# Fused attention layer on 8 cores: the quantised weight pieces moved out of the last context part

**Profiler page.** One profiled execution on the slowest core, in us unless ns is written; L12 is line 12 of the kernel. 1 busy time (PEld: TensorE's weight loads), 2 busy tenths in 40 slices (PEclk: granted clock), 3 DMA queues, 4 the chain that ended last, 5 costly groups with the idle time before them and its releaser, 6 DMA issues. The chain is left out here.

```text
span 908.2 us, 14778 instructions; the slowest of 8 cores (902.6 to 908.2 us)
## 1 busy us (share of the span) xinstructions
PE 848.1 (93%) x4926; PEld 673.7 (74%) x4926; DVE 613.2 (68%) x1456; ACT 492.6 (54%) x1016; POOL 416.6 (46%) x478
## 2 busy tenths in 40 slices
PE   7979999999999999999999999999998898889897
PEld 6757687777786877777878777778676676668785
DVE  4765777887556877875668778756688787743433
ACT  3454378776323878753248787542576565621411
POOL 2356128984431388843313889333135444520012
PEclk9999999999999999999999999999999999999989
DMA  8626123233010222330103232301023322220730
GB/s 232 209 82 185 35 70 94 76 105 111 24 36 23 83 81 76 105 110 24 36 24 88 76 95 92 105 24 36 27 90 106 105 82 82 70 106 1 215 112 7
DMA packets 42203, 75.83 MB, mean 84 GB/s; under 512 B 4560, under 2 KB 16848, under 8 KB 41104
## 3 DMA queue, kind: packets, MB, share of 16 engines
q1 hardware_dynamic: 42128, 74.89, 27.1%
HBM read 64.26 MB, written 10.62 MB: 82 GB/s over the span
## 5 line engine op out<-in xcount | busy, mean ns | idle before, releaser
L609 PE MATMUL x_ps_s<-x_kT_hi,x_q 128*128 128x512 f32 x512 | 214.5, 423 | 10.0 <-DVE x_max_new L961 6.9
L976 DVE TENSOR_TENSOR x_pT_lo<-x_ps_pT,x_pT_hi 128x512 fp32r<-128x512 f32 x256 | 175.9, 687 | 69.4 <-ACT x_pT_hi L799 68.2
L799 ACT CAST x_pT_hi<-x_ps_pT 128x512 fp32r<-128x512 f32 x256 | 149.9, 586 | 133.1 <-PE x_ps_oT L634 124.0
L622 PE MATMUL x_ps_pT<-all_ident,all_p 128*128 128x128 f32 x1024 | 154.2, 273 | 3.2 <-DVE x_pT_lo L976 3.2
L622 PEld LDWEIGHTS x_ps_pT<-all_ident,all_p 128*128 128x128 f32 x1024 | 127.0, 141 | 38.0 <-DVE x_pT_lo L976 6.6
L784 ACT ACTIVATE all_p<-all_p,x_max_new 128x1024 f32<-128x1024 f32 x128 | 147.6, 1153 | 5.8 <-DVE x_max_new L961 5.7
L609 PEld LDWEIGHTS x_ps_s<-x_kT_hi,x_q 128*128 128x128 f32 x512 | 96.9, 189 | 38.1 <-DVE x_max_new L961 9.2
L634 PE MATMUL x_ps_oT<-x_pT_hi,x_v_hi 128*128 128x512 f32 x256 | 122.0, 476 | 2.4 <-ACT x_oT L805 2.4
L961 DVE CUSTOM_DVE_ANT_0 all_p<-x_ps_s,all_mask,x_max_mid 128x512 f32<-128x512 f32 x128 | 94.6, 743 | 14.2 <-PE x_ps_s L609 14.2
L634 PE MATMUL x_ps_oT<-x_pT_lo,x_v_hi 128*128 128x512 f32 x256 | 101.4, 396 | 0.0
L634 PE MATMUL x_ps_oT<-x_pT_hi,x_v_lo 128*128 128x512 f32 x256 | 101.1, 395 | 0.0
(11 more groups left out here) (224 smaller groups left out, 1685.6 us busy)
## 6 DMA issues: line engine op xcount, KB each, us to landing
x_q<-q_dram SPq DMA_DIRECT2D x30, 512.0 KB, 4.0
all_tw<-in_ffn_w SPq DMA_DIRECT2D x48, 256.0 KB, 2.9
x_c_in<-in_context SPq DMA_DIRECT2D x32, 256.0 KB, 3.1
ternary_dram<-x_tr SPq DMA_DIRECT2D x48, 128.0 KB, 2.8
all_p<-in_Wq SPq DMA_DIRECT2D x4, 1024.0 KB, 12.0
q_dram<-x_q SPq DMA_DIRECT2D x8, 512.0 KB, 2.9
all_mask<-in_mask SPq DMA_DIRECT2D x8, 512.0 KB, 7.5
x_c_in<-in_Wo SPq DMA_DIRECT2D x8, 512.0 KB, 3.8
```

What stands on the lines that cost most here:

```text
L609: last = nc.tensor.matmul(ps_s[n % 2][:, :], q[:, unit % 2, a, r * P:(r + 1) * P], b[:, u // QT, c * BANK:(c + 1) * BANK], start=(k == 0), ...
L622: last = nc.tensor.transpose(ps_pT[n % 2][:, r * P:(r + 1) * P], p[:, u % 2, r, e * P:(e + 1) * P], ident[:, :])
L799: nc.scalar.copy(pT_hi[:, n % 2, :], ps_pT[n % 2][:, :]).then_inc(pT_hi_done, 1)
L976: nc.vector.tensor_tensor(pT_lo[:, n % 2, :], ps_pT[n % 2][:, :], f32(pT_hi[:, n % 2, :]), ALU.subtract).then_inc(pT_lo_done, 1)
```

**Old kernel.**

- median of 3 runs: 911.47 us (910.66 to 912.24)
- the profiled execution: 910.17 us, span 908.2 us on its slowest core
- TensorE busy: 848.1 us (93%)
- VectorE busy: 613.2 us (68%)
- ScalarE busy: 492.6 us (54%)
- GpSimd busy: 416.6 us (46%)

**Reference program.**

```python
def reference(x, ctx, mask, Wq, bq, Wk, bk, Wv, bv, Wo, qn_w, kn_w, ...):
    # x (2, 256, 512), ctx (2, 4096, 512); 16 query heads, 4 key/value heads of 128
    q = rmsnorm(heads(layernorm(x) @ Wq + bq), qn_w)
    k = rmsnorm(heads(ctx @ Wk + bk), kn_w); v = heads(ctx @ Wv + bv)
    x = x + merge(softmax(q @ k.T / sqrt(128) + mask) @ v) @ Wo
    x = x + differential_attention(layernorm(x))       # 16 heads, 256 keys
    # feed-forward with weights quantised to three levels, groups of 64
    w = w_fp32.astype(bfloat16); w_g = w.reshape(-1, 64)
    scale = clip(mean(abs(w_g)), 1e-08)
    w_q = w + (clip(round(w_g / scale), -1, 1) * scale - w)
    gate, up = split(layernorm(x) @ w_q_gate_up.T)
    return x + rms_norm(silu(gate) * up) @ w_q_proj.T
```

**Modification.** Before, each of the four parts has 12 pieces: in parts 0 to 2 one every 3.25 steps, begun from step 3 on; in part 3 one every 4 steps. After, parts 0 to 2 have 16 each and part 3 none: fourteen at the same spacing of 3.25 steps but from step 0 on, and two more among the key and value tiles that stand between this part and the next. Those two use `ps_turn` for their group sum, the others `ps_v`.

```diff
--- before.py
+++ after.py
@@ -81,6 +81,9 @@
     return ap.bitcast(F32)
 
 
+PART_PIECES = PIECES // (PARTS - 1)
+STEP_PIECES = PART_PIECES - 2
+
 FIRST_SCORES = (0, 8, 1, 9, 2, 3, 4, 5, 6, 7, 10, 11, 12, 13)
 
 
@@ -115,14 +118,13 @@
 
 
     ternary_lag = {"Qb": 3, "Qc": 5, "Qd": 6, "Qe": 7, "Qf": 8, "Qg": 11}
-    per_part = PIECES // PARTS
-    ternary_begin = ([p * STEPS + 13 * j // 4 for p in range(PARTS - 1) for j in range(per_part)]
-                     + [(PARTS - 1) * STEPS + 4 * j + 1 for j in range(per_part)])
+    ternary_begin = {p * STEPS + 13 * j // 4 - 3: p * PART_PIECES + j
+                     for p in range(PARTS - 1) for j in range(STEP_PIECES)}
 
     def ternary(step):
         for what, lag in ternary_lag.items():
             if step - lag in ternary_begin:
-                order.append((what, 0, ternary_begin.index(step - lag)))
+                order.append((what, 0, ternary_begin[step - lag]))
 
 
     early = {47: "C0", 48: "C1", 49: "C2", 50: "K0", 52: "K1", 54: "X0 K2", 56: "V0 C3 X1", 57: "K3", 58: "V1 C4 X2",
@@ -132,12 +134,17 @@
              "C5 G6 Y4 G7 Y5 K4 Y6 V3 Y7 X3 I0")
 
     output_weights = [6, 7, 10, 11, 14, 15, 18, 19, 24, 25, 28, 29, 40, 41, 44, 45]
-    late = ("C6 K5 X4 S0 V4 C7 S8 K6 X5 S1 V5 S9 K7 X6 S2 V6 S3 X7 V7 S4 E0 S5 E1 S6 E2 S7 E3 S10 S11 S12 T0 H0 A0 "
-            "S13 T1 H1 B0")
+    late_first = ("C6 K5 X4 S0 V4 C7 S8 K6 X5 S1 V5 S9 K7 X6 S2 V6 S3 X7 V7 S4 E0 S5 E1 S6 E2 S7 E3 S10 S11 S12 T0 H0 "
+                  "A0 S13 T1 H1 B0")
+    late = ("C6 K5 Qb0 X4 S0 V4 Qc0 Qd0 C7 S8 K6 Qe0 Qf0 Qb1 X5 S1 V5 Qc1 Qd1 S9 K7 Qe1 Qf1 X6 S2 V6 S3 X7 V7 Qg0 S4 "
+            "E0 S5 E1 S6 E2 S7 E3 S10 S11 S12 T0 H0 A0 S13 T1 H1 B0 Qg1")
 
     def add(part, text):
         for word in text.split():
-            order.append((word[0], part, int(word[1:])))
+            if word[0] == "Q":
+                order.append((word[:2], 0, (part - 1) * PART_PIECES + STEP_PIECES + int(word[2:])))
+            else:
+                order.append((word[0], part, int(word[1:])))
 
 
     exponentials = (0, 1, 3, 4)
@@ -150,7 +157,7 @@
             add(part, "V3")
         if part >= 1:
             order.append(("J", part - 1, UNITS - 1))
-        add(part, late)
+        add(part, late if part >= 1 else late_first)
         for n in range(STEPS):
             u, e = n // ET, n % ET
             if n + LEAD < SCORES:
@@ -394,7 +401,7 @@
             return a.rearrange("p (h d) -> p h d", d=HD)
 
         def tsum_bank(i):
-            return ps_turn if i >= PIECES - PIECES // PARTS else ps_v
+            return ps_turn if i % PART_PIECES >= STEP_PIECES else ps_v
 
         def over_heads(a):
             return a.unsqueeze(2).to_broadcast([P, GROUP, HD])
```

**After the run.** The edit saved 1.2% of the run time.

The changed kernel takes 901.6 us (median of 4 runs, 900.28 to 902.54) against 911.51 us for the one before (4 runs, 910.66 to 912.24). The ratio is 0.9883, 95% interval 0.9865 to 0.99: 9.9 us faster by the medians. The medians and ratios of the kernels further down leave out runs in which the cores of one die ran slower at a lower granted clock, which leaves the kernel with the group sums one step later only two runs (908.57 and 907.44 us) and no interval.

The account below looks back on a forecast made before the run. TensorE was taken to bound the kernel, so only filling or opening its idle time moves the end. The terms summed as 911.5 - 7 - 4 + 1.5 = 902.0 us, 8 times in 10 between 896.5 and 908.0.

Parts of the forecast that it names:

- What bounds the kernel: Whole kernel: TensorE bounds it, and only what fills its idle time, 8.2 and 11.9 us in part 3, moves the end.
- 7 us for the bank: Part 3: group sums wait 9.7 us in 6 waits for the turning bank; 7 us of it counted as gained.
- The second wait, 4 us: Part 3: projection waits 5.3 + 3.0 us behind a piece's ScalarE work; five units x 1.05 us, 4 us counted.
- The loss in parts 0 to 2: Boundaries between parts: two added pieces stand ahead of a key tile's normalising; 0.5 us lost at each of three.
- The way to the other side: GpSimd's pieces delay boundaries three times 4.5 us and part 3 gains only 3 us: 922 us; slower given 0.05.
- Its second half: Part 3: the waits taken away come back as waits for VectorE, leaving 3 us gained.

**Why the prediction was right in the total and off in two of its terms.**

The forecast was 902.0 us (896.5 to 908.0), the measured time 901.6 us. It was made of waits removed in part 3, worth 7 + 4 = 11 us, and 1.5 us lost at the boundaries.

**What bounds the kernel: right.** TensorE does the same 848 to 849 us of work, and the end moved with its idle time: on the slowest core 20.0 us of idle time in the 176 us of part 3 became 6.1 us in 158 us.

**The main cause.** The whole gain is in part 3, which on the median core takes 16.9 us less (197.7, then 180.8 us). With the twelve pieces of part 3 simply left out it takes 180.0 us and the kernel 898.0 us. Of the 16.9 us, 2.8 are group sums that moved to other parts (twelve matmuls of 0.23 us). About 12 are waits of TensorE for VectorE and for the bank that the group sums shared: on the core with the shortest part 3 they fell from 17.5 to some 5.5 us. The rest, some 2 us, is in part two things that the prediction did not have. Six of eight cores had 3.4 us at half clock in part 3 before, which made it 1.2 us longer, and none has it after. And SyncE issued the tail's small transfers only when the last piece was ready, so that VectorE waited 1.1 to 1.9 us for them on three cores, the slowest one among them; with the pieces finished earlier no core waits. Such waits stood on one to five of eight cores in every kernel where GpSimd worked on full pieces in part 3, and on none where its work was cut to 4 columns or the pieces were gone. About 1 us of the 16.9 is not accounted for.

**The term that was wrong in mechanism: 7 us for the bank.** The prediction read 9.7 us of TensorE's waits at the group sum as the price of the bank that it shares with the attention output, and took 2.7 us off for VectorE. Leaving the group sums out alone made part 3 only 2.5 us shorter, the time of the matmuls themselves, and the kernel 0.2% faster; the waits came back as 5.5 + 1.6 us for scores and as 3.6 us for probabilities, which had been 1.6. With VectorE's and GpSimd's work on the pieces cut to 4 columns, and the pieces moved behind the attention output's halves, the bank's wait stayed at 9.4 us and part 3 took 189.0 us. So two things hold TensorE at the same places, the bank and VectorE's backlog from the pieces. From the 192.5 us with the pieces merely moved behind the halves, leaving out the group sums gave 2.6 us and relieving VectorE 3.5, all pieces gone 12.5 us. The change took the bank's use and the backlog away together, and of the 9.7 us only 1.3 us came back, as waits for scores: 8.4 us where 7 were counted. The sum had not seen this second cause; that its 7 us came near is luck. How much of the joint gain is ScalarE's part of the pieces no run shows.

**The second wait, 4 us: right.** Absolute value and sign stood ahead of the attention output's high half on ScalarE, 1.05 us each time. Moving the pieces' stages behind the halves cut the projection's waits from 6.2 to 2.2 us on cores without the late transfer, and part 3 by 4.0 us, to 192.5. The 8.3 us that the prediction read, on the slowest core, held 2.0 us of that transfer. The whole kernel showed no clear gain from the move, 0.9984 of before with an interval of 0.995 to 1.0018.

**The loss in parts 0 to 2: mechanism right at the boundaries, sum too small.** I gave 0.5 us to each boundary. The trace shows exactly that, GpSimd's key tile 0.5 us late three times. But parts 0 to 2 grew by 7.4 us: 2.8 us of moved group sums and 4.6 us more waits, where the prediction had 1.5. The missing 3.1 us are waits for VectorE in the steps: TensorE's waits for scores went from 5.8 to 8.4 us, those for probabilities from 1.6 to 2.3. The longest, 1.3 us in each part, stands in the seventh unit, right behind the last added pieces and beside the next part's first context tiles. Beginning at step 3 instead of 0 did not help (494.2 us against 493.5 for the three parts), so it is the number of pieces.

**The sum.** Part 3 gave 14.1 us beyond the moved sums where 11 were forecast, parts 0 to 2 took 4.6 where 1.5 were. The two errors are 3.1 us each and cancel, so that the total came within 0.4 us is luck.

**The way to the other side did not come.** The boundaries lost 0.5 us each and not 4.5, since GpSimd's queue had room between them (16.39 of 28 us busy). Its second half, waits that come back as waits for VectorE, is what happened when the bank alone was freed, but not when the pieces left part 3.

**What to carry to other kernels.**

A wait names what ended it last, not what it is worth: before crediting one, look at what the engine that ends it was doing in the microseconds ahead, and whether the waiter's next operations need that same engine. Two causes at one place can give little one at a time and much together (here 2.6 and 3.5 us, and 12.5 us with the work gone), so a change that takes work away whole can be worth more than the sum of single repairs. When work moves into a stretch that looks full of one engine and roomy on the others, count the moved work's own time and look at where its last additions land. Look also at what was queued behind the work that leaves: here small transfers of the tail waited for the last piece. And read a wait on several cores, not on the slowest alone, before it becomes a term of a sum.

**What the runs showed of the hardware that was not expected.**

VectorE's operations with both inputs in SBUF are slowed by GpSimd's. The weights' low half took 1.53 us beside GpSimd's 1.17 and 1.61 us operations, and 0.68 us in the same place without them. With the pieces placed behind the halves, the median over its 16 executions was 1011 ns, and 683 ns when GpSimd worked on 4 columns; the addition of the attention output went from a median of 852 to 692 ns. VectorE's operation with one input in PSUM (the normalised output) took 0.67 to 0.68 us in both. On one core of the kernel before, the 24 executions of the two operations in part 3 took 24.1 us in sum and without pieces 17.4 us, though the low half's median is the same in both (681 to 689 ns): some executions meet GpSimd and others do not. The Trainium skill says this in "SBUF — State Buffer", section "Who interferes with whom": a VectorE instruction with two SBUF inputs contends with a GpSimd instruction that reads SBUF, one with at most one such input does not. These traces agree.

The granted clock in part 3 is not the same on all cores. Before, six of eight cores had a stretch of 3.4 us (one had two) at 1.2 instead of 2.4 GHz there. On core 5 it began at 721.7 us, 0.5 us after the end of a wait of 2.13 us for the bank; before that TensorE had idled 1.2 to 1.3 us four times between 676 and 707 us. All seven stretches begin within 1 us after such a wait of 2.1 us ends, but cores 1 and 2 had the same waits and no stretch. With the pieces gone no core had one, nor with GpSimd's or both engines' work cut, nor with the group sums one step later; with VectorE's work cut two had, with the group sums left out three (five with the pieces behind the halves as well), and with the pieces behind the halves alone seven. No run isolates what brings it about.
